# Attention value products as four 32-column TensorE tiles instead of two of 64

## The diff under test

The products of a unit are made by four matmuls instead of two. Each has 32 columns of the values, half a head, as weights, and writes 32 partitions of psO; the two halves of a head read the same 512 columns of PB. The place in the order of work, the accumulation and every wait are as they were.

```diff
-                for hh in range(2):
-                    lo = 1024 * kc + 64 * (2 * pr + hh)
-                    t.matmul(PSO[64 * hh:64 * hh + 64, :], VT[:, lo:lo + 64],
-                             PB[u % (2 * NPV)][:, 512 * hh:512 * hh + 512],
+
+                for q in range(4):
+                    lo = 1024 * kc + 128 * pr + 32 * q
+                    t.matmul(PSO[32 * q:32 * q + 32, :], VT[:, lo:lo + 32],
+                             PB[u % (2 * NPV)][:, 512 * (q // 2):512 * (q // 2) + 512],
                              start=(kc == 0), stop=(kc == NTC - 1),
-                             tile_position=(0, 64 * hh))
+                             tile_position=(0, 32 * q))
```

## What the kernel has to compute

```python
HEADS, DHEAD = 16, 64
xn = layernorm(x) * gamma
q, k, v = heads(xn @ Wq), heads(xn @ Wk), heads(xn @ Wv)
q, k = rotary(q) * DHEAD ** -0.5, rotary(k)
kt = einsum('bhnd,hde->bhne', k, W_bilinear)
attn = softmax(einsum('bhid,bhjd->bhij', q, kt))
out = einsum('bhij,bhjd->bhid', attn, v)      # the products of this change
x = layernorm(x + merge(out) @ Wo)
r = sigmoid(mix(x, mu_r) @ W_r.T)
x = layernorm(x + r * (square(relu(mix(x, mu_k) @ W_k.T)) @ W_v.T))
```

## The kernel as it stood

| | |
|---|---|
| Time, median of 2 runs | 990.69 us (989.74 to 991.63) |
| Time of the profiled execution | 991.82 us |
| Its span, slowest core (core 2) | 990.3 us, cores 969.1 to 990.3 us |
| TensorE matmul busy | 868.7 us (88%), 6272 matmuls |
| ScalarE busy | 651.6 us (66%) |
| VectorE busy | 536.6 us (54%) |
| psO (L1241) | 1024 matmuls, busy 141.7 us, mean 394 ns |
| psL (L1251) | 2048 matmuls, busy 83.3 us, mean 279 ns |

### One profiled run, no edit

The page is one execution under the profiler, slowest core; times in us unless marked ns, Lnnn a source line. Parts: engine busy times, 40 slices in busy tenths (PEclk is TensorE's granted clock), DMA queues, the critical chain, the costliest instruction groups (busy, mean ns, idle before and its releaser), DMA issues.

```text
span 990.3 us, 20203 instructions; the slowest of 8 cores (969.1 to 990.3 us)
## 1 busy us (share of the span) xinstructions
PE 868.7 (88%) x6272; PEld 343.6 (35%) x6272; DVE 536.6 (54%) x1006; ACT 651.6 (66%) x695; POOL 295.6 (30%) x383
## 2 busy tenths in 40 slices
PE   3899999889998868978999798899989889996794
PEld 2563333223333312333333233333323333332441
DVE  3654556343456552677444466744547763457743
ACT  3551333567876758797888879788887968881212
POOL 5333555200243321143301223330122333122422
PEclk9878888789999979999999999999999999999797
DMA  8893110000031314440405642040475408267102
GB/s 213 252 216 57 33 34 14 13 1 3 11 74 37 77 25 107 98 97 2 80 9 106 145 123 55 1 86 12 97 160 118 87 1 169 35 125 158 26 1 85
DMA packets 24907, 75.33 MB, mean 76 GB/s; under 512 B 5352, under 2 KB 10856, under 8 KB 20072
## 3 DMA queue, kind: packets, MB, share of 16 engines
q0 software_dynamic: 9536, 48.50, 26.4%
q1 hardware_dynamic: 15272, 25.54, 8.1%
HBM read 101.55 MB, written 8.39 MB: 111 GB/s over the span
## 4 chain that ended last, share of the span: by engine, by line
PE 68%; issue 10%; DVE 9%; ACT 8%; POOL 3%; DMA 1%; DVEq 0%; ACTq 0%; POOLq 0%; SPq 0%
PE psO L1241 10%; ACT PB L738 6%; PE psA L1218 6%; PE psL L1251 6%; PE psB L1218 5%; PE psG L1176 4%; PE psF L1188 4%; PE psG L1115 3%; PE psF L1115 3%; PE psF L1097 3%; PE psB L1115 2%; PE psG L1065 2%; PE psF L1065 2%; PE psF L1165 2%; DVE BNS L766 2%
## 5 line engine op out<-in xcount | busy, mean ns | idle before, releaser
L738 ACT ACTIVATE PB<-psA,CVEC 128x1024 bf16<-128x1024 f32 x256 | 285.5, 1115 | 144.7 <-PE psA L1218 140.2
L738 ACT ACTIVATE PB<-psB,CVEC 128x1024 bf16<-128x1024 f32 x256 | 284.0, 1109 | 0.0
L1241 PE MATMUL psO<-PB,VT 128*64 128x512 bf16 x1024 | 141.7, 394 | 2.2 <-DVE OST L968 1.4
L1218 PE MATMUL psB<-QT,KTT 64*128 64x512 bf16 x512 | 101.6, 389 | 28.7 <-ACT PB L738 28.3
L571 POOL TENSOR_TENSOR EO<-TROT,TROT 128x512 bf16<-128x512 f32 x64 | 79.8, 1267 | 115.6 <-DVE TROT L836 108.9
L642 POOL TENSOR_TENSOR QT<-OST,RSP 128x512 bf16<-128x512 f32 x31 | 43.0, 1387 | 237.7 <-DVE RSP L979 224.8
L1218 PE MATMUL psA<-QT,KTT 64*128 64x512 bf16 x512 | 102.3, 396 | 10.6 <-ACT PB L738 8.3
L1251 PE MATMUL psL<-PB,ONES 128*32 128x256 bf16 x2048 | 83.3, 279 | 0.0
L979 DVE COPY RSP<-RCP 32x256 f32<-32x256 f32 x256 | 75.3, 294 | 8.3
L1241 PEld LDWEIGHTS psO<-PB,VT 128*64 128x64 bf16 x1024 | 47.7, 110 | 64.5 <-issue 42.1
L527 POOL TENSOR_SCALAR RS<-MV 128x1 f32<-128x1 f32 x48 | 16.5, 345 | 164.2 <-DVE MV L776 163.9
(11 more groups left out here) (273 smaller groups left out, 1237.1 us busy)
## 6 DMA issues: line engine op xcount, KB each, us to landing
XTL<-xres POOLq DMA_DIRECT2D x16, 512.0 KB, 15.6
XRES<-xres SPq DMA_DIRECT2D x32, 256.0 KB, 4.7
out<-Y SPq DMA_DIRECT2D x16, 512.0 KB, 2.7
WF<-wr POOLq DMA_DIRECT2D x7, 1024.0 KB, 11.2
WF<-wvf POOLq DMA_DIRECT2D x7, 1024.0 KB, 10.2
WF<-wkf POOLq DMA_DIRECT2D x6, 1024.0 KB, 12.0
WF<-wo POOLq DMA_DIRECT2D x6, 1024.0 KB, 15.2
TAB<-tab SPq DMA_DIRECT2D x4, 1024.0 KB, 16.1
```

Source lines behind the costliest of these rows:

```text
L738: s.activation(out=PB[u % (2 * NPV)][:], in_=SBANK[u % 2][:], func=AF.Exp, scale=f32(0.125), bias=CVEC[:, blk:blk + 1]).then_inc(f_exp, 1)
L1218: ins = t.matmul(SBANK[u % 2][:, 512 * hh:512 * hh + 512], KTT[64 * hh:64 * hh + 64, 2048 * pr + 128 * kc:2048 * pr + 128 * kc + 128], QT[ ...
L1241: t.matmul(PSO[64 * hh:64 * hh + 64, :], VT[:, lo:lo + 64], PB[u % (2 * NPV)][:, 512 * hh:512 * hh + 512], start=(kc == 0), stop=(kc == NT ...
```

## Forecast, written ahead of the run

TensorE's instruction stream was taken as the bound where the change acts. At least 128 x 0.11 = 14 us, about 80% counting (11 us), less some waits, left 9 to 10 us saved: 981 us, range 972 to 993 us.

## Measured

New time over old: 0.9893, so faster.

| | before | after |
|---|---|---|
| Time, median | 991.64 us (10 runs, 989.74 to 1078.2) | 980.11 us (11 runs, 977.0 to 982.13) |
| Profiled execution: time / span of the slowest core | 991.82 / 990.3 us | 980.84 / 979.3 us |
| Spans of the eight cores | 969.1 to 990.3 us | 973.4 to 979.3 us |
| TensorE matmuls, busy | 6272, 868.7 us | 7296, 854.4 us |
| ScalarE, busy | 651.6 us | 651.8 us |

The ratio of after to before is 0.9893, with a 95% interval of 0.9873 to 0.9912: 10.6 us less of 991.64, a real gain of 1.1%, inside the 2% band. The ratio is taken from the executions in the fast state alone (the one of 1078.2 us was in a slower state), and so it gives 10.6 us where the medians differ by 11.5. The clock does not explain the gain: the slowest core was granted 0.929 of the full TensorE clock in the profiled execution of before and 0.927 in that of after.

What follows compares the result with a forecast made beforehand.

Steps and rivals of the forecast that it cites:

- TensorE's instruction stream is the bound in the attention: In the attention TensorE seldom waits; between 300 and 850 us its largest wait, for ScalarE's exponentials, is 27.5 us.
- a change of tile shape costs about 0.11 us: Products psO to sums psL: 0.98 us less four streams of 0.217 us (0.87 us) leaves 0.11 us per switch.
- four narrow tiles keep the pace of two wide ones: In psO, matmuls double from 1024 to 2048, but four tiles side by side should take one stream of 0.217 us.
- The feared way to a slower kernel: Loads and matmuls of psO too many to hide: 0.25 us per quad, 17 us more against 10 saved, 998 us.
- the switch goes and the others stay: Only the psO to psL switch goes; others stay, such as psB to psO (0.10 us) and psL to psF (0.13 us).
- The sum: Over 128 groups of four units: at least 14 us gross, 11 us counting, 9 to 10 us after some becomes waits.
- The 80%: Share of the saving that counts: 99 us of psO on the chain that ended last, out of about 125 us.

## Looking back

### Why the prediction was right

The main cause of the outcome: the products and the sums of the softmax now have the same tile shape, 128 rows by 32 columns, and so TensorE no longer pays about 0.11 us at each of the 142 places where it goes from the products to the sums. From the first product of a group to its first sum took 0.98 us before and 0.87 us after (medians of 114 groups). With products and sums both 64 columns wide (and half of the sums left out) the kernel took 0.9886 of the time of before, with the narrow products of this change beside sums made 64 columns wide (the same half left out) 1.0000, and the change itself took 0.9893. It is the equality that gains, not the narrowness.

- **That TensorE's instruction stream is the bound in the attention** held for the larger part. The kernel got 10.6 us faster, and ScalarE's wait for the scores fell by 10.3 us, from 140.2 to 129.9 us. It is not the bound everywhere: TensorE itself waited 28.3 us for the exponentials before and 31.2 us after.
- **That a change of tile shape costs about 0.11 us**, read off what is left of 0.98 us after four times the 0.217 us that 512 moving columns take, held. With products and sums taken in turns, unit by unit, in the shapes of before, six more changes in a group cost 0.70 us, 0.117 us each, and the kernel went from 978.08 to 1046.26 us. With the same order and equal shapes it took 0.9852 of before, so neither the change of accumulator nor that of the moving length costs it. "Mode switching requires drain", says the Trainium skill, page TensorEngine Tiling (Array Packing), section Key Properties. The traces agree as far as the starts of the loads tell: before, the first weights of the sums load at 508.19 us, when their first matmul starts; after, they load 0.22 us ahead of it, under the last products.
- **That four narrow tiles keep the pace of two wide ones** held: twice the matmuls were busy for 142.0 us against 141.7. The feared way to a slower kernel, 0.25 us for each quad (four tiles side by side), did not come: the 16 products of a group take 0.88 us up to the start of the sums, at most 0.22 us per quad.
- **That the switch goes and the others stay** held to 0.02 us: the scores to the products take 0.32 us in both, the sums to the next job 0.54 against 0.56 us.
- **The sum** came out, with two terms a little off in opposite ways. Forecast were at least 128 changes of 0.11 us, 14 us gross, of which about 80%, 11 us, count, and 9 to 10 us after further waits. There are 142 such changes, since 14 of the 128 groups are split in two, and at 0.11 us they make 15.6 us. The 80% was 99 us of products on the chain that ended last, over 125 us; over all 142 places the products take about 132 us up to the sums, so the share is nearer 74%. How much was lost off the chain and how much in waits was not measured apart; together, 10.6 of 15.6 us, 68%, reached the end. In the profiled executions the matmul busy time fell by 14.3 us (868.7 to 854.4) and the rest of the span rose by 3.3 us, while the wait for the exponentials rose by 2.9 us. The forecast of 981 us stands against 980.11 us.

### What to carry to other kernels

Count the changes of tile shape in TensorE's order of work, as one counts columns: here each cost 0.10 to 0.12 us, about half a matmul of 512 columns, and narrower tiles, four side by side in the place of two, cost no time of their own (at most 0.22 us for 512 moving columns either way). Give neighbours the same shape, whichever it is, and put what has one shape together. In a timeline of starts the cost is what is left after the columns are paid for. The busy time of the products' own row does not show it (141.7 us before, 142.0 after), since a matmul's modelled length, 393 ns in the mean, reaches over the gap, and so the gap counts as busy. It shows only in the engine's total, which fell by 14.3 us.

### What the runs showed of the hardware beyond that

- With equal shapes, taking turns is free: in turns of one unit's products and one unit's sums, four units take 1.42 us, the same as four units of products and then four of sums. With unequal shapes the same order took 2.24 us.
- The cost of a change lies near the length of one weight load, but does not follow it: in the median of the whole groups, products to sums took 0.98 us with loads of 96 ns behind the change (sums in tiles of 32 columns after products of 64), and also 0.98 us with loads of 109 ns (tiles of 64 after 32). Whether the load's own time is what is paid stays open.
- The mean granted clock differs from core to core and from chip to chip for one and the same kernel, and goes with a larger difference in time than this change makes. In the profiled execution of before, the core at 0.960 (core 6) had a span of 969.1 us and the core at 0.929 (core 2) one of 990.3 us. In the experiments nearly all cores were granted about 0.96, and the kernel before took 978.08 us there. That is why only ratios against the kernel before on the same chip are compared.
